# Shift rows of a two-pass softmax: one transpose and one masked write per quad of heads

## The chip, the cores and the metric

One Trainium2 chip, all eight cores. Each core runs the same program on its own quarter of one of the two batches; the cores don't talk to each other. The time is the device time in microseconds of the slowest core. A core has TensorE (PE; its weight loads are listed as PEld), VectorE (DVE), ScalarE (ACT), GpSimd (POOL) and SyncE (SP), which here issues nearly all DMAs. Each engine works through its own instructions in order; semaphores tie them together.

## The reference, cut to what matters

```python
x = x + xattn0(layernorm(x), ctx)                   # single head, width 512
x = x + ffn0(layernorm(x))                          # LoRA experts, gated by row 0
x = x + xattn1(layernorm(x), ctx, ctx, mask)        # 16 heads of depth 32:
#   logits = q @ k.T / sqrt(32) + mask * NEG;  attn = softmax(logits);  out = (attn @ v) @ Wo + bo
x = x + ffn1(x)                                     # 512 -> 128 -> 2048 -> gelu -> 128 -> 512
```

Two batches, 1024 query tokens and 2048 context tokens each, float32. A core owns 256 query tokens (`OWN`), two tiles of 128 (`QT` = 2). The change touches only the third line.

## The kernel before

The program is three stages, which share every engine's queue. `first_stage` (to about 200 us) does the first attention, the LoRA part, and the projections of the second attention: keys (`k`, written to DRAM as a high and a low half), values (`v`) and queries (`query1`). `second_stage` (201 to 312 us) is the 16-head attention. `third_stage` is the output projection and the last feed-forward part.

**Operands.** The 16 heads are taken in four quads of `HPQ` = 4. For a head, `k_aug` holds one column per context token and `q_aug` one per query token. Rows 0 to 95 carry the 32 channels three times, as halves whose products add up to a float32 product (`THREE` in `load_head` and `load_q`). Below them, `q_aug` has two rows for the shift, minus the maximum of the token's scores, split into a high and a low part; `k_aug` has ones there. The last two rows carry the mask (`k_aug`) and ones (`q_aug`). One matmul with 100 rows (`K_ROWS`) so gives score + mask - maximum, and the exponential needs nothing else.

**First pass.** The maximum must be known before. So for each quad 32 tiles of scores (`("tile", u, h, t, n)`: head, query tile, 512 context tokens) are computed with the shift rows at zero (`first` on PE, `score_tile`, L1088) into three PSUM banks in turn, and DVE reduces each to a column of maxima (L1222). A tile may be computed once DVE has read the tile three places before. For quad 0 this happens in the first stage as `early` (L771 on DVE), beside the value projection.

**The turn.** After a quad's last tile, `shift_of` makes 16 columns out of the maxima, a high and a low one for each of 8 blocks (head, query tile); they are columns 96 to 111 of the tile `shift`, [128 tokens, 112], whose first 96 columns are zero (L1166 to L1172). They must come to partitions 96 and 97 of `q_aug`. `turn_shift` does that with eight transposes, one per block, each of a window of 98 columns of `shift` that ends with the block's two (L1252), four into each of two PSUM banks. DVE then copies two partitions x 512 out of each bank (`move_shift`, L1177). The two halves are two items of the first-pass order. For quad 0 the banks are those of the second pass and ScalarE copies the second half (L1136).

**Second pass.** A quad has 16 steps (`g`), one for each 128 context tokens. `second(g)` is four matmuls (L1282), ScalarE takes the exponential (L1143), `values(g)` multiplies it with the values (L1294), and the sums over context go through a pair sum (GpSimd L1119, for the last quad DVE L1183) and matmuls with ones (L1301). Two steps are one period. PE's order within a period is written out by hand: `second(2p)`, first-pass items of place 0, `second(2p+1)`, place 1, the values and sums of the period before (`visit`), place 2. `QUAD1_SLOTS` and `LATER_SLOTS` say how many first-pass tiles of the next quad each place takes. The turn of quad u stands in front of place 0 of the last period of quad u-1, and the first `second` of quad u waits for its copies.

**Loads.** SP issues all this in an order given by `ORDER`. `load_head` (L1053) loads mask rows (L1059), ones (L1060, from the constant tile `rows` in SBUF) and keys (L1063). Ten heads have a slot of their own; the other six reuse slots and load only keys. `load_q_rows` writes zeros and ones under the queries of a quad (L1068), `load_q` (L1072) the queries.

Of the kernel before, what the change touches and what calls it, by code (L numbers as in the profile page):

```python
# [11 lines left out]
ALU = mybir.AluOpType  # L12
# [31 lines left out]
K_SHIFT = 3 * HD  # L44
K_MASK = K_SHIFT + 2
K_ROWS = K_MASK + 2
# [128 lines left out]
def memory(nc, ctx):  # L175
# [14 lines left out]
    m.ones = sb("ones", [P, P])  # L190
    m.rows = sb("rows", [K_ROWS - K_SHIFT, 512])
    m.down_w, m.up_w, m.router = sb("down_w", [P, CT, ER]), sb("up_w", [P, C]), sb("router", [P, CT, E])
# [90 lines left out]
def first_stage(nc, d, s, sh, m, sem):  # L283
# [20 lines left out]
    act_done, dve_done, pool_done, const_ready = sh.act_done, sh.dve_done, sh.pool_done, sh.const_ready  # L304
    early_done, table_loaded = sem("early_done"), sem("table_loaded")
    ring_done, attend_done = sem("ring_done"), sem("attend_done")
    stage_loaded = [sem(f"stage_loaded{i}") for i in range(SLOTS)]
# [126 lines left out]
    def gpsimd(pool):  # L434
# [7 lines left out]
        pool.wait_ge(const_ready, CONSTS - 3)  # L442
        nc.gpsimd.memset(m.rows[0:2, :], 0.0).then_inc(const_ready, 1)
        nc.gpsimd.affine_select(out=ident[:, :], in_=ident[:, :], compare_op=ALU.not_equal, fill=1.0, base=0,
# [4 lines left out]
        for step in ORDER:  # L449
            dve_before = DVE_AT[step] - increments(step)[1]  # L450
            if step[0] == "moments":
                t, _, rows = TILES[step[2]]
                pool.wait_ge(dve_done, dve_before + 2)
                nc.gpsimd.tensor_tensor(rstd[0:rows, t:t + 1], var[0:rows, t:t + 1], power[0:rows, :], ALU.pow
                                        ).then_inc(pool_done, 1)
            elif step[0] == "norm":

# [537 lines left out]
def first_pass_order():  # L995

    beside = [[[], [], []] for _ in range(PERIODS)]
    before = []  # L1000
    for u in range(1, QUADS):
        start = (u - 1) * QP
        tiles = [("tile", u, h, t, n) for h in range(HPQ) for t in range(QT) for n in range(NCH)]
        slots = QUAD1_SLOTS if u == 1 else LATER_SLOTS
        places = [(start + p, place) for p, counts in slots.items() for place, n in enumerate(counts) for _ in range(n)]
        if u == 1:
            before, tiles = tiles[:LED], tiles[LED:]
        assert len(places) >= len(tiles)
        for tile, (p, place) in zip(tiles, places):
            beside[p][place].append(tile)  # L1010
        at = beside[start + TURN_PERIOD][0]
        at[0:0] = [("turn", u, 0), ("turn", u, 1)]
    return before, beside


def second_stage(nc, d, s, sh, m, sem):
# [36 lines left out]
    def load_head(sp, head):  # L1053

        quad, rows, slot = head // HPQ, slice(head % HPQ * HD, (head % HPQ + 1) * HD), head % HEAD_SLOTS
        if head >= HEAD_SLOTS:
            sp.wait_ge(second_done, KT * ((head - HEAD_SLOTS) // HPQ + 1))
        else:
            sp.dma_start(k_aug[slot][K_MASK:K_ROWS, :].bitcast(F32), s["mask"]).then_inc(head_loaded[slot], 16)  # L1059
            sp.dma_start(k_aug[slot][K_SHIFT:K_MASK, :].rearrange("l (n q) -> l n q", n=NCH).bitcast(F32),  # L1060
                         m.rows[2:4, :].unsqueeze(1).to_broadcast([2, NCH, 512])).then_inc(head_loaded[slot], 16)
        for i, half in enumerate((0, 1, 0)):
            sp.dma_start(k_aug[slot][i * HD:(i + 1) * HD, :].bitcast(F32), s["k"][half, quad, rows, :]  # L1063
                         ).then_inc(head_loaded[slot], 16)

    def load_q_rows(sp, u):

        sp.dma_start(q_aug[u][K_SHIFT:K_ROWS, :, :].rearrange("l h q -> l (h q)").rearrange(  # L1068
            "l (n q) -> l n q", q=512).bitcast(F32), m.rows[:, :].unsqueeze(1).to_broadcast(
            [K_ROWS - K_SHIFT, HPQ * OWN // 512, 512])).then_inc(q_rows_loaded[u], 16)  # L1070
# [19 lines left out]

    def shift_rows(u, half, bank):

        return (q_aug[u][K_SHIFT:K_MASK, 2 * half:2 * half + 2, :],
                ps[K_SHIFT:K_MASK, bank, :].rearrange("l (h q) -> l h q", h=2))

# [31 lines left out]
    def scalar(act):  # L1127
        def move_both(u):
            act.wait_ge(values_done, (u + 1) * KT)
            act.wait_ge(sums_done, (u + 1) * QP)  # L1130
            if u > 0:
                act.wait_ge(o_scaled, u)
            nc.scalar.activation(both[:, :], ps[:, BOTH, :], ACT.Copy).then_inc(both_moved, 1)

        act.wait_ge(turn0_done, 2)
        nc.scalar.activation(*shift_rows(0, 1, SECOND[0] + 1), ACT.Copy).then_inc(shift_moved, 1)  # L1136
        for g in range(STEPS):
            act.wait_ge(second_done, g + 1)
            if g >= P_SLOTS:
                act.wait_ge(values_done, g - P_SLOTS + 1)  # L1140
                act.wait_ge(*pair_ready((g - P_SLOTS) // 2))
            at = SECOND[g % 2]
            nc.scalar.activation(probs[g % P_SLOTS][:, :, :].rearrange("p (a b) q -> p a (b q)", a=2),  # L1143
                                 ps[:, at:at + 2, :], ACT.Exp).then_inc(exp_done, 1)
            if g % 2 == 1 and g >= KT:
                u, at = g // KT - 1, g % KT // 2
                if at == MOVE_AT:
                    move_both(u)
                elif at == BIAS_AT:
                    act.wait_ge(o_scaled, u + 1)  # L1150
                    nc.scalar.activation(o_all[:, u, :], o_all[:, u, :], ACT.Identity, bias=m.bv1[:, u:u + 1]
                                         ).then_inc(o_biased, 1)

    def vector(dve):
# [20 lines left out]

        def move_shift(u, half, bank):
            return v.tensor_copy(*shift_rows(u, half, bank))  # L1177

# [35 lines left out]
        def first(x):  # L1214
# [3 lines left out]
            if x[0] == "turn":  # L1218
                move_shift(x[1], x[2], bank).then_inc(first_read, 1)
                return  # L1220
# [6 lines left out]
        dve.wait_ge(turn0_done, 1)  # L1227
        move_shift(0, 0, SECOND[0]).then_inc(shift_moved, 1)
        for x in before:
# [14 lines left out]
    def tensor(pe):  # L1244
        mm = nc.tensor.matmul

        def turn_shift(u, half, bank):

            pe.wait_ge(shift_step, (u + 1) * SHIFT_STEPS)
            for i in range(2 * QT):  # L1250
                at = 2 * (half * 2 * QT + i)
                last = nc.tensor.transpose(ps[0:K_MASK, bank, cols(i)], shift[:, at:at + K_MASK], ident[:, :])  # L1252
            return last

        def first(x):
# [7 lines left out]
            if x[0] == "turn":  # L1263
                last = turn_shift(x[1], x[2], bank)
            else:
# [6 lines left out]
        def second(g):  # L1272
            u, kt = divmod(g, KT)
            if kt == 0 and u > 0:
                pe.wait_ge(first_read, first_at[("turn", u, 1)] + 1)
            if g >= 2:
                pe.wait_ge(exp_done, g - 1)
            else:
                pe.wait_ge(shift_moved, 2)
                pe.wait_ge(sh.act_done, ACT_AT[("v", NCH - 1, CT - 1)])  # L1280
# [53 lines left out]

        for half in range(2):
            turn_shift(0, half, SECOND[0] + half).then_inc(turn0_done, 1)
        for x in before:
# [271 lines left out]
```

## Time and profile before

| | us |
|---|---|
| median of 3 runs | 344.62 (344.35 to 344.66) |
| profiled execution | 345.44 |
| its span, slowest core (6) | 343.7 |
| spans of the eight cores | 341.9 to 343.7 |
| PE busy | 328.9 (96%) |
| DVE busy | 222.9 (65%) |
| ACT busy | 150.3 (44%) |
| POOL busy | 115.8 (34%) |

The span runs from the first to the last instruction of a core. Busy time of PE counts overlapping matmuls once, so a busy PE isn't one at its peak. Where a row gives a start and a duration, both are in microseconds from the span's start. The transposes and the copies behind them lie at 201, 229, 259 and 288 us.

### The profile page before, as it was taken

Reading aid. Unit: us, or ns where it says so; the run is one execution under the profiler, and the core shown is the slowest. Engines: PE = TensorE matmul, PEld = TensorE weight load, DVE = VectorE, ACT = ScalarE, POOL = GpSimd, SP = SyncE. Lnnn points to the kernel's source line nnn. Section 1 sums busy time; section 2 is a strip of 40 time slices with the busy share of each in tenths; the row PEclk is TensorE's granted clock in tenths of the full one; section 3 lists DMA queues with packets and bytes.
Section 4 is the critical chain, followed back from the end, with each engine's and each line's share of the span. In section 5 each row is a group of like instructions: output and inputs, shape, how many; then the busy total and the mean of one; then the engine's idle time right before and its main releaser. Section 6 shows DMA issues by size and latency. Waiting matters only on the chain.

```text
span 343.7 us, 6345 instructions; the slowest of 8 cores (341.9 to 343.7 us)
## 1 busy us (share of the span) xinstructions
PE 328.9 (96%) x2401; PEld 259.3 (75%) x2401; DVE 222.9 (65%) x383; ACT 150.3 (44%) x235; POOL 115.8 (34%) x94
## 2 busy tenths in 40 slices
PE   1999999999998999999999999999999999999896
PEld 1898989898898988677888776667667666564695
DVE  5573845588739672634558888887876984785411
ACT  1473414404836261041321144556555565982363
POOL 5030301000892252560300007557657757200400
PEclk9999999999999999999999999999999999999999
DMA  7999998595999389430725118009504970000001
GB/s 187 310 320 278 146 250 287 158 199 90 132 206 240 88 196 235 93 85 0 166 73 130 50 51 190 9 13 230 130 0 125 292 231 2 0 2 2 2 15 48
DMA packets 23214, 45.18 MB, mean 131 GB/s; under 512 B 4618, under 2 KB 7690, under 8 KB 21500
## 3 DMA queue, kind: packets, MB, share of 16 engines
q1 hardware_dynamic: 22892, 44.76, 53.2%
q8 instruction: 20, 0.33, 0.4%
q14 instruction: 10, 0.08, 0.1%
q10 hardware_dynamic: 292, 0.01, 0.1%
HBM read 34.03 MB, written 8.93 MB: 125 GB/s over the span
## 4 chain that ended last, share of the span: by engine, by line
PE 85%; DMA 6%; DVE 6%; POOL 1%; ACT 1%; issue 1%; DVEq 0%
PE ps L164 21%; PE ps L903 12%; PE ps L1088 9%; PE ps L1294 9%; PE ps L1282 8%; PE ps L863 7%; DMA stage<-in_wv0T 5%; PE ps L1301 4%; DVE part_max L1222 3%; PE ps L880 3%; PE ps L1496 2%; PE ps L1490 2%; PE ps L1460 2%; PE ps L937 2%; PE ps L835 1%; DVE inverse L1197 1%
## 5 line engine op out<-in xcount | busy, mean ns | idle before, releaser
L1143 ACT ACTIVATE exps<-ps 128x1024 f32<-128x1024 f32 x64 | 62.9, 1024 | 40.6 <-PE ps L1282 40.6
L1119 POOL TENSOR_TENSOR pair_sum<-exps,exps 128x1024 f32<-128x1024 f32 x24 | 57.3, 2386 | 66.8 <-ACT exps L1143 66.8
L1222 DVE TENSOR_REDUCE part_max<-ps 128x1 f32<-128x512 f32 x96 | 61.2, 680 | 13.7 <-PE ps L1088 13.4
L1088 PE MATMUL ps<-k_aug,q_aug 100*128 100x512 f32 x128 | 48.2, 430 | 0.8 <-DVE part_max L1222 0.7
L903 PE MATMUL ps<-w_kv,ctxT 128*128 128x512 f32 x192 | 48.5, 396 | 0.0
L164 PE MATMUL ps<-ctxT,w_kv 128*128 128x512 f32 x192 | 45.0, 392 | 0.0
L903 PEld LDWEIGHTS ps<-w_kv,ctxT 128*128 128x128 f32 x192 | 35.8, 188 | 8.5 <-issue 0.5
L1282 PEld LDWEIGHTS ps<-q_aug,k_aug 100*128 100x128 f32 x256 | 36.9, 188 | 6.8 <-ACT exps L1143 2.1
L164 PEld LDWEIGHTS ps<-ctxT,w_kv 128*128 128x128 f32 x192 | 35.6, 188 | 7.3
L1282 PE MATMUL ps<-q_aug,k_aug 100*128 100x256 f32 x256 | 40.4, 286 | 0.0
L1294 PE MATMUL ps<-exps,v_sb 128*32 128x256 f32 x512 | 34.4, 385 | 0.0
L1088 PEld LDWEIGHTS ps<-k_aug,q_aug 100*128 100x128 f32 x128 | 23.0, 188 | 14.9 <-DVE part_max L1222 10.9
L574 ACT ACTIVATE v_sb<-ps 128x512 f32<-128x512 f32 x16 | 9.6, 597 | 48.1 <-PE ps L903 48.0
L571 ACT ACTIVATE k_part<-ps,bk 128x512 fp32r<-128x512 f32 x16 | 10.9, 688 | 32.7 <-PE ps L164 27.3
L164 PEld LDWEIGHTS ps<-folded,ctxT 128*128 128x128 f32 x192 | 23.4, 189 | 0.2
L164 PE MATMUL ps<-folded,ctxT 128*128 128x258 f32 x192 | 23.5, 282 | 0.0
L723 DVE SCALAR_TENSOR_TENSOR k_part<-ps,bk,k_part 128x512 fp32r<-128x512 f32 x16 | 11.8, 740 | 17.9 <-ACT k_part L571 16.7
L771 DVE TENSOR_REDUCE early_max<-ps 128x1 f32<-128x1024 f32 x16 | 19.5, 1224 | 5.2 <-PE ps L1088 5.2
L1294 PEld LDWEIGHTS ps<-exps,v_sb 128*32 128x32 f32 x512 | 13.5, 109 | 12.4 <-issue 5.4
L937 PE MATMUL ps<-exps_high,ctx_high 128*128 128x258 f32 x64 | 18.3, 286 | 1.2 <-DVE ctx_low L744 1.2
L937 PE MATMUL ps<-exps_high,ctx_low 128*128 128x258 f32 x64 | 18.1, 282 | 0.0
L937 PE MATMUL ps<-exps_low,ctx_high 128*128 128x258 f32 x64 | 18.0, 282 | 0.0
(197 smaller groups left out, 498.3 us busy)
## 6 DMA issues: line engine op xcount, KB each, us to landing
k_aug<-scratch_k SPq DMA_DIRECT2D x48, 256.0 KB
scratch_k<-k_part SPq DMA_DIRECT2D x32, 256.0 KB, 7.8
stage<-in_ctxT SPq DMA_DIRECT2D x4, 1024.0 KB, 16.4
stage<-in_ctx SPq DMA_DIRECT2D x4, 1024.0 KB, 8.9
q_aug<-q_part SPq DMA_DIRECT2D x48, 32.0 KB, 1.9
w_q_v<-in_wq0T SPq DMA_DIRECT2D x4, 256.0 KB, 6.7
w_k<-in_wk SPq DMA_DIRECT2D x1, 1024.0 KB, 10.0
stage<-in_wk SPq DMA_DIRECT2D x1, 1024.0 KB, 13.0
```

Source lines behind the costliest of these rows:

```text
L164: last = nc.tensor.matmul(out, w, x, start=(k == 0), stop=(k == len(pairs) - 1))
L771: v.tensor_reduce(m.early_max[:, i // 2, i % 2:i % 2 + 1], ps[:, at:at + 2, :].rearrange("p n k -> p (n k)"), AX_X, ALU.max).then_inc(dve_ ...
L863: last = mm(out, w, x, start=(k == 0), stop=(k == len(pairs) - 1))
L903: last = mm(out, w, x, start=(j == 0), stop=(j == len(pairs) - 1))
L937: last = mm(ps[:, c, 0:NT], rows[a][:, k, cols(c)], exps[b][:, k, :], start=(n + k + i == 0), stop=(n == NCH - 1 and k == CT - 1 and i == ...
L1088: return nc.tensor.matmul(out, q_aug[u][:, h, cols(t)], k_aug[(u * HPQ + h) % HEAD_SLOTS][:, n * 512:(n + 1) * 512], start=True, stop=True)
L1119: nc.gpsimd.tensor_tensor(pair_sum[j % 2][:, :, :], probs[2 * j % P_SLOTS][:, :, :], probs[(2 * j + 1) % P_SLOTS][:, :, :], ALU.add).then_ ...
L1143: nc.scalar.activation(probs[g % P_SLOTS][:, :, :].rearrange("p (a b) q -> p a (b q)", a=2), ps[:, at:at + 2, :], ACT.Exp).then_inc(exp_do ...
L1222: v.tensor_reduce(part_max[:, h * QT + t, n:n + 1], ps[:, bank, :], AX_X, ALU.max).then_inc(first_read, 1)
L1282: last = mm(ps[:, SECOND[g % 2] + h // 2, h % 2 * OWN:(h % 2 + 1) * OWN], k_aug[(u * HPQ + h) % HEAD_SLOTS][:, cols(kt)], q_aug[u][:, h, : ...
L1294: last = mm(ps[h * HD:(h + 1) * HD, BOTH, 0:OWN], v_sb[kt // CT][:, kt % CT, (u * HPQ + h) * HD:(u * HPQ + h + 1) * HD], probs[g % P_SLOTS ...
L1301: last = mm(ps[h * HD:(h + 1) * HD, bank, at:at + OWN], ones[:, 0:HD], exps[:, h, :], start=begin, stop=end, skip_group_check=True)
```

## The change

The query operand gets 16 shift rows (`SHIFT_ROWS`), 96 to 111, instead of two, and the key operand 16 rows of ones; the mask rows move to 112 and 113, so an operand has 114 rows. The whole tile `shift` is transposed at once: rows 96 to 111 of the result hold the high and low parts of all eight blocks. Block n of the queries may only see rows 96 + 2n and 97 + 2n. So one DVE instruction per quad writes all eight blocks, reading the transposed tile once per block and multiplying it with a mask `block`, [row, block], which is one on those two rows and zero elsewhere. GpSimd makes the mask once, at the step `("query", 0)` of the first stage. A turn is one item of the first-pass order, and ScalarE has no part in turn 0.

```diff
-K_MASK = K_SHIFT + 2
+SHIFT_ROWS = 2 * HPQ * QT
+K_MASK = K_SHIFT + SHIFT_ROWS
 K_ROWS = K_MASK + 2
...
-    m.rows = sb("rows", [K_ROWS - K_SHIFT, 512])
+    m.rows = sb("rows", [2 * HD, 512])
+    m.block = sb("block", [P, HPQ * QT])
...
-        nc.gpsimd.memset(m.rows[0:2, :], 0.0).then_inc(const_ready, 1)
+        nc.gpsimd.memset(m.rows[0:SHIFT_ROWS, :], 0.0).then_inc(const_ready, 1)
...
+            elif step == ("query", 0):
+                nc.gpsimd.memset(m.block[:, :], 1.0).then_inc(block_made, 1)
+                pool.wait_ge(block_made, 1)
+                nc.gpsimd.affine_select(out=m.block[:, :], in_=m.block[:, :], compare_op=ALU.is_ge, fill=0.0,
+                                        base=-K_SHIFT, pattern=[[-2, HPQ * QT]], channel_multiplier=1
+                                        ).then_inc(block_made, 1)
+                pool.wait_ge(block_made, 2)
+                nc.gpsimd.affine_select(out=m.block[:, :], in_=m.block[:, :], compare_op=ALU.is_ge, fill=0.0,
+                                        base=K_SHIFT + 1, pattern=[[2, HPQ * QT]], channel_multiplier=-1
+                                        ).then_inc(block_made, 1)
...
-        at = beside[start + TURN_PERIOD][0]
-        at[0:0] = [("turn", u, 0), ("turn", u, 1)]
+        beside[start + TURN_PERIOD][0].insert(0, ("turn", u))
...
-                         m.rows[2:4, :].unsqueeze(1).to_broadcast([2, NCH, 512])).then_inc(head_loaded[slot], 16)
+                         m.rows[HD:HD + SHIFT_ROWS, :].unsqueeze(1).to_broadcast([SHIFT_ROWS, NCH, 512])
+                         ).then_inc(head_loaded[slot], 16)
...
-            "l (n q) -> l n q", q=512).bitcast(F32), m.rows[:, :].unsqueeze(1).to_broadcast(
+            "l (n q) -> l n q", q=512).bitcast(F32), m.rows[0:K_ROWS - K_SHIFT, :].unsqueeze(1).to_broadcast(
...
-    def shift_rows(u, half, bank):
-        return (q_aug[u][K_SHIFT:K_MASK, 2 * half:2 * half + 2, :],
-                ps[K_SHIFT:K_MASK, bank, :].rearrange("l (h q) -> l h q", h=2))
+    def shift_rows(u, bank):
+        blocks = [SHIFT_ROWS, HPQ * QT, P]
+        return (q_aug[u][K_SHIFT:K_MASK, :, :].rearrange("r h (t q) -> r (h t) q", t=QT),
+                ps[K_SHIFT:K_MASK, bank, 0:P].unsqueeze(1).to_broadcast(blocks),
+                m.block[K_SHIFT:K_MASK, :].unsqueeze(2).to_broadcast(blocks))
...
-        act.wait_ge(turn0_done, 2)
-        nc.scalar.activation(*shift_rows(0, 1, SECOND[0] + 1), ACT.Copy).then_inc(shift_moved, 1)
...
-        def move_shift(u, half, bank):
-            return v.tensor_copy(*shift_rows(u, half, bank))
+        def move_shift(u, bank):
+            return v.tensor_tensor(*shift_rows(u, bank), ALU.mult)
...
         dve.wait_ge(turn0_done, 1)
-        move_shift(0, 0, SECOND[0]).then_inc(shift_moved, 1)
+        dve.wait_ge(sh.block_made, 3)
+        move_shift(0, SECOND[0]).then_inc(shift_moved, 1)
...
-        def turn_shift(u, half, bank):
+        def turn_shift(u, bank):
             pe.wait_ge(shift_step, (u + 1) * SHIFT_STEPS)
-            for i in range(2 * QT):
-                at = 2 * (half * 2 * QT + i)
-                last = nc.tensor.transpose(ps[0:K_MASK, bank, cols(i)], shift[:, at:at + K_MASK], ident[:, :])
-            return last
+            return nc.tensor.transpose(ps[0:K_MASK, bank, 0:P], shift[:, :], ident[:, :])
...
-                pe.wait_ge(first_read, first_at[("turn", u, 1)] + 1)
+                pe.wait_ge(first_read, first_at[("turn", u)] + 1)
...
-                pe.wait_ge(shift_moved, 2)
+                pe.wait_ge(shift_moved, 1)
...
-        for half in range(2):
-            turn_shift(0, half, SECOND[0] + half).then_inc(turn0_done, 1)
+        turn_shift(0, SECOND[0]).then_inc(turn0_done, 1)
```

## Rows read from the trace of the kernel before

**Rows 1.** Shares of the span of the chain that ended last, by engine.

```profile
PE 85%; DMA 6%; DVE 6%; POOL 1%; ACT 1%; issue 1%; DVEq 0%
```

**Rows 2.** Chain pieces around turn 1: start us, us in the chain, what.

```profile
226.57 1.00 PE ps L1294 x16
...
228.90 0.88 PE ps L1252 x8
...
230.73 1.00 PE ps L1294 x16
...
233.99 1.00 PE ps L1294 x16
```

**Rows 3.** Timeline, turn 0: start us, us, engine, line, operation, operands, count [idle before].

```profile
200.97 1.03 PE L1252 MATMUL ps<-ident,shift 128*98 128x128 f32 x8
...
201.60 0.70 DVE L1177 CAST q_aug<-ps 2x512 fp32r<-2x512 f32 x1 [0.80 <-PE ps L1252]
...
202.37 7.26 DVE L1222 TENSOR_REDUCE part_max<-ps 128x1 f32<-128x512 f32 x12
202.68 0.54 PEld L1282 LDWEIGHTS ps<-q_aug,k_aug 100*128 100x128 f32 x4
```

**Rows 4.** DVE instructions over 1024 elements: duration ns min/median/max, first and last start.

```profile
L1183 DVE TENSOR_TENSOR pair_sum<-exps,exps x7: 1165/1226/1226, 293.6 to 308.3; 128x1024 f32<-128x1024 f32 x7
...
L771 DVE TENSOR_REDUCE early_max<-ps x16: 1215/1225/1225, 178.0 to 198.9; 128x1 f32<-128x1024 f32 x16
```

**Rows 5.** Timeline around turn 1.

```profile
227.91 2.38 POOL L1119 TENSOR_TENSOR pair_sum<-exps,exps 128x1024 f32<-128x1024 f32 x1 [1.22 <-ACT exps L1143]
...
228.47 0.69 DVE L1222 TENSOR_REDUCE part_max<-ps 128x1 f32<-128x512 f32 x1 [0.87 <-PE ps L1088]
...
231.33 0.35 PEld L1301 LDWEIGHTS ps<-pair_sum,ones 128*32 128x32 f32 x8
...
232.09 0.19 PEld L1088 LDWEIGHTS ps<-k_aug,q_aug 100*128 100x128 f32 x1 [0.41 <-DVE part_max L1222]
```

**Rows 6.** Timeline around turn 3.

```profile
287.60 2.39 POOL L1119 TENSOR_TENSOR pair_sum<-exps,exps 128x1024 f32<-128x1024 f32 x1 [1.44 <-ACT exps L1143]
...
288.14 1.03 ACT L1143 ACTIVATE exps<-ps 128x1024 f32<-128x1024 f32 x1 [0.62 <-PE ps L1282]
...
289.49 1.02 ACT L1143 ACTIVATE exps<-ps 128x1024 f32<-128x1024 f32 x1 [0.32 <-PE ps L1282]
...
290.06 0.35 PEld L1301 LDWEIGHTS ps<-pair_sum,ones 128*32 128x32 f32 x8
...
293.03 0.16 PEld L1301 LDWEIGHTS ps<-pair_sum,ones 128*32 128x32 f32 x8 [0.47 <-POOL pair_sum L1119]
...
293.78 0.60 ACT L1133 ACTIVATE bo<-ps 128x512 f32<-128x512 f32 x1 [0.25 <-issue]
```

**Rows 7.** Timeline of SP's queue at 166 us, and the first early tile on PE.

```profile
166.35 0.65 SPq L1060 DMA_DIRECT2D k_aug<-rows  x1
167.03 1.38 SPq L1063 DMA_DIRECT2D k_aug<-scratch_k  x3
171.21 8.25 SPq L1075 DMA_DIRECT2D q_aug<-q_part  x12
...
177.08 0.42 PEld L1088 LDWEIGHTS ps<-k_aug,q_aug 100*128 100x128 f32 x2
```

**Rows 8.** Query loads (L1075) issued from 172 to 173 us.

```profile
DMA to landing us min/median/max: 3.0/3.0/3.1
```

**Rows 9.** DMA traffic from 166 to 169 us.

```profile
DMA packets 120, 0.72 MB, mean 240 GB/s; under 512 B 32, under 2 KB 32, under 8 KB 32
```

**Rows 10.** Weight loads of 128 and 100 rows: busy us, mean ns, idle before.

```profile
L903 PEld LDWEIGHTS ps<-w_kv,ctxT 128*128 128x128 f32 x192 | 35.8, 188 | 8.5 <-issue 0.5
...
L1088 PEld LDWEIGHTS ps<-k_aug,q_aug 100*128 100x128 f32 x128 | 23.0, 188 | 14.9 <-DVE part_max L1222 10.9
```

**Rows 11.** Timeline of GpSimd after the first norms.

```profile
21.34 1.44 POOL L485 TENSOR_TENSOR w_kv<-stage,w_kv 128x512 fp32r<-128x512 f32 x1 [13.59 <-ACT w_kv L517]
```

More of the change, by code:

```diff
@@ L305, in first_stage @@
     early_done, table_loaded = sem("early_done"), sem("table_loaded")
+    block_made = sh.block_made = sem("block_made")
     ring_done, attend_done = sem("ring_done"), sem("attend_done")
@@ L1218, in first @@
             if x[0] == "turn":
-                move_shift(x[1], x[2], bank).then_inc(first_read, 1)
+                move_shift(x[1], bank).then_inc(first_read, 1)
                 return
@@ L1263, in first @@
             if x[0] == "turn":
-                last = turn_shift(x[1], x[2], bank)
+                last = turn_shift(x[1], bank)
             else:
```

## The prediction, made before the changed kernel ran

> **What bounds the kernel now.** I read four views. The shares of the chain that ended last come first: TensorE (PE) holds 85% of it, VectorE (DVE) and DMA 6% each [rows 1]. A microsecond taken from PE's queue counts, then, unless something else is late just behind it. Next the pieces of that chain around one turn [rows 2]: from the values matmuls at 226.57 to the next at 230.73 is 4.16 us, and from there to 233.99, a period with the same three first-pass tiles and no turn, 3.26 us. Everything between is PE's, piece behind piece, and the eight transposes hold 0.88 us of it. Third, the timeline at each turn, for who else is close [rows 3, 5, 6]. Fourth, SyncE's (SP) queue, since the change also alters DMAs [rows 7].
>
> The 32 transposes stand in four groups of eight, at 201, 229, 259 and 288 us. I call them turns 0 to 3. Turns 1 and 2 look alike (0.88 us in the chain in both, 30 us apart), so one is shown.
>
> **Transposes.** Eight hold 0.88 us, 0.11 us each [rows 2]. Seven of eight go: 0.77 us of PE per turn. One alone lasts about 1.03 - 0.77 = 0.26 us to its end [rows 3].
>
> A transpose streams the 128 columns of ident and costs 0.11 us in this chain. The Trainium skill (TensorE: Matmul & The Clock Gate, Back-to-back issue gap) gives about 81 ns per matmul of 128 columns in a stream of weight loads and matmuls; by it the saving would be 0.57 us per turn. The trace has a duration for the thing itself, so it decides.
>
> **The DVE write.** Two casts of 2x512 (0.70 us one; in turns 1 to 3 DVE does both, in turn 0 ScalarE does the second [rows 3]) become one TENSOR_TENSOR of 16x1024. A two-operand DVE instruction over 1024 elements took 1.226 us with both operands in SBUF, and a reduction of 1024 elements out of PSUM 1.225 us [rows 4]: neither the second operand nor PSUM costs anything there. I take 1.22 us; the lower end is the shortest of these, 1.165. No row has an operand repeated by a zero step. The farthest row for the same operation and length is GpSimd's, 2.38 us [rows 5], and that is the upper end. I stay with 1.22 because those rows are DVE's own.
>
> **Turn 0 (201 us): +0.05.** PE begins the transposes at 200.97, the fourth ends near 201.57 and the cast starts at 201.60. With a single one the write starts near 200.97 + 0.26 + 0.03 = 201.26 and ends at 202.48. The first reduction (L1222) began at 202.37 [rows 3]. One begins 0.085 us before its predecessor's end (12 of them fill 7.26 us, 0.605 each, and each lasts 0.69), so it now begins at 202.40: 0.03 later. DVE then works without a gap until 209.63 with PE waiting on it, so this counts. The first `second` matmuls, released at 202.68, come near 202.54, 0.14 earlier, but what follows them waits for DVE. Taken +0.05; the ends are -0.14 (DVE doesn't decide) and +1.2 (a write of 2.38).
>
> **Turns 1 and 2 (229, 259 us): -0.77 each.** What could be late next [rows 5]? (a) GpSimd's pair sum. Its reader on PE at 231.33 moves to 230.56; the sum is ready at 227.91 + 2.38 = 230.29, earlier by 0.27. (b) The turn's bank. The third tile after the turn (weights at 232.09) needs it read and would come at 231.32. DVE ends the reduction of 228.47 at 229.16, then writes until 230.4: 0.9 us to spare, and the tiles between need only reductions that end by then. (c) The next quad's first `second` needs the same write and stands behind that tile. (d) ScalarE waits for PE before its exponentials there, so it follows. The time isn't taken back later either: where DVE or GpSimd enters the chain it starts on what PE hands it. The ends are -0.77 and -0.28, as in turn 3.
>
> **Turn 3 (288 us): only -0.28.** No first-pass tile fills PE here, and GpSimd is at its heels [rows 6]. The sums at 290.06 need the pair sum that ends at 287.60 + 2.39 = 289.99, so they can move by 0.02 only and the 0.77 us turn into a wait. A second path gains. The exponential of 289.49 follows matmuls that come 0.77 earlier, but can't start before its predecessor ends, 288.14 + 1.03 = 289.17: -0.32. GpSimd's next sum waits for it, and PE's sums at 293.03 for that (0.47 us idle before them), so these come 0.32 earlier. ScalarE's copy at 293.78 starts 0.25 us after its exponentials end, so 0.25 is what is left on its side. Taken -0.28, between -0.24 and -0.77.
>
> **Wider operands.** 114 rows instead of 100 in the contraction: weight loads of 128 and of 100 rows both take 188 ns [rows 10]. Zero at both ends.
>
> **The mask on GpSimd.** One memset and two selects of eight elements behind the last norm of the first group; its next work is at 21.34, after 13.59 us idle [rows 11]. Zero; the added DVE wait at 201 us is met 180 us earlier. Without that cover it would be three short instructions, under 1 us.
>
> **DMAs.** Ten loads of ones grow from 16 to 128 KB and four query ones from 16 to 72 KB, 1.34 MB in all, issued between 119 and 209 us. On SP such a load takes 0.65 us for 8 pieces of 2 KB [rows 7]; it will have 64. The closest place is the pair for heads 6 and 7: it ends at 168.41 and the query loads begin at 171.21, so SP has 2.80 us to spare. Head 0's third query load starts at 172.5 and lands 3.1 us later [rows 8], near 175.6; the first early tile loads weights at 177.08, 1.5 us later. The 0.22 MB added by both heads take 0.22 MB / 240 GB/s = 0.9 us at that stretch's rate [rows 9], if they delay everything behind them. Hidden; the upper end is the last rival.
>
> The Trainium skill (DMA: Bandwidth & Descriptors, Why a DMA increments its semaphore by 16 and not by 1) says that the outermost size decides how many engines a transfer uses: two before, sixteen after. By it the two busiest carry what they carried, and even the 0.9 us would be nearly gone; the sum would be the same.
>
> **Sum.** +0.05 - 0.77 - 0.77 - 0.28 = -1.77 us. The profiled execution took 345.44 us (span 343.7 and 1.7 around it), which gives 343.67. It lies 0.82 above the median of 344.62, so the median should be near 342.9, 0.5% less.
>
> **Rivals.**
> - Every turn gives PE's time (chance 0.10): GpSimd's spans are rough, so the wait in turn 3 may not exist, and turn 0 gives its 0.14. -0.14 - 3 x 0.77 = -2.45: 342.2. Against it: PE's 0.47 us idle behind GpSimd at 293.03.
> - In turns 1 and 2 the time becomes a wait too, as in turn 3 (0.12): 3 x -0.28 + 0.05 = -0.8: 343.8. For it: the 0.27 us between GpSimd's sum and its reader. Against it: tiles fill these periods, and no wait for GpSimd stands there.
> - The write takes 2.38 us because of its zero steps (0.08). Turn 0 then costs 1.2, and in turns 1 and 2 the third tile waits until 229.18 + 2.38 + 0.05 = 231.6, 0.3 each: 1.15 + 0.6 above the forecast, 344.6, no change.
> - Slower (0.08): issuing on SP grows with the pieces, to 0.65 x 8 = 5.2 us. Heads 6 and 7 then hold SP 9.1 us longer, 6.3 beyond its free 2.8. The query loads start at 177.5, head 0 lands near 181.9 instead of 175.6, and PE stands for 4.8 us behind 177.08: 342.9 + 4.8 = 347.7. It decides from 0.65 + (2.8 + 1.5)/2 = 2.8 us per load.
>
> **Numbers.** The forecast has the remaining 0.62, its own range 342.4 to 343.4. Faster by over 0.2% (0.7 us, about what a measurement of this kernel can tell from none): the forecast, the first rival and over half of the second, 0.79. Within 0.2%: the rest of it and most of the third, 0.12. Slower: the fourth and a remainder of the third, 0.09. The range 342.1 to 344.5 takes in the first two rivals and most of the third; the slower case stays outside.
>
> **What would show it.** Four transposes and four DVE writes near 1.22 us in all; values to values over turns 1 and 2 about 3.4 us instead of 4.16; in turn 3 a wait of PE before the sums near 289; the rows load on SP near 0.65 us and no gap on PE at 177. The forecast is wrong if the write lasts over 1.6 us, if SP is late at 171, or if the turn periods stay above 4 us.

## The result, and the profile after

The changed kernel takes 343.22 us (median of 6 runs, 343.06 to 343.35), the kernel before 344.60 (6 runs, 344.35 to 345.03): a ratio of 0.9958, 95% interval 0.9948 to 0.9969, so 1.38 us or 0.4% less. The forecast was 342.9, with 1.77 us of gain.

The profiled execution took 343.34 us (span 341.6, core 3), against 345.44 before: 2.10 us less. Some 0.66 of that is no work of the change: the slowest core came to its first transpose at 200.19 instead of 200.85 (over the eight cores that start lies between 199.0 and 200.9 before, 199.1 and 200.3 after; the means are 199.91 and 199.70). So I read each kernel from the first transpose's weight load to the end of its last output addition. That stretch, called the tail, is 140.52 to 140.60 us on the eight cores before (mean 140.57) and 138.99 to 139.05 after (mean 139.02): 1.55 us less. Later numbers are of the tail. The medians of the whole time give 1.38; the 0.17 between the two is less than the start of the tail varies. The experiments' chips granted TensorE less of its clock (0.95 to 0.97 on one half of the chip, 0.99 on the other), so their whole times don't compare with 343; the tail on the less slowed half repeats (before's with widened operands 140.55 to 140.60 on one chip and 140.57 to 140.58 on another; the changed kernel's again 139.01 to 139.05).

Shares of the profile page of after; its chain still is PE's above all (76%, on a core whose first stages waited more than those of [rows 1]):

```profile
PE 76%; DMA 8%; DVE 7%; ACT 3%; issue 2%; POOL 2%; SPq 1%; DVEq 0%; ACTq 0%; POOLq 0%
```

The new instructions of after by line and form (min/median/max in ns, first and last start):

```profile
L1267 PEld LDWEIGHTS ps<-ident,shift x4: 130/131/131, 200.2 to 286.1; 128*112 128x112 f32 x4
...
L1193 DVE TENSOR_TENSOR q_aug<-ps,block x4: 1229/1230/1231, 200.6 to 286.5; 16x1024 fp32r<-16x1024 f32 x4
...
L1073 SPq DMA_DIRECT2D k_aug<-rows x10: 591/624/792, 119.9 to 207.8; - x10
```

Four transposes, four writes of 1.23 us: operands with zero steps cost what the full ones of [rows 4] cost.

The chain of waits of after around turn 1 (start us, us in the chain, what), which answers [rows 2]:

```profile
226.05 1.00 PE ps L1308 x16
...
228.37 0.11 PE ps L1267
228.48 0.24 PE ps L1102
...
229.43 1.00 PE ps L1308 x16
...
232.69 1.00 PE ps L1308 x16
```

Values to values over the turn is 3.38 us, from 4.16; the period behind it is 3.26 as before. One transpose holds 0.11 us. Turn 2 gives the same (0.76).

Timeline of after at turn 0 (start us, us, engine, line, operation, operands, count [idle before]), for [rows 3]:

```profile
200.19 0.13 PEld L1267 LDWEIGHTS ps<-ident,shift 128*112 128x112 f32 x1 [0.17 <-DVE shift L1188]
...
200.59 1.23 DVE L1193 TENSOR_TENSOR q_aug<-ps,block 16x1024 fp32r<-16x1024 f32 x1 [0.46 <-PE ps L1267]
...
201.18 1.01 PE L1102 MATMUL ps<-k_aug,q_aug 114*128 114x512 f32 x3 [0.63 <-ACT v_sb L588]
201.85 2.48 DVE L1238 TENSOR_REDUCE part_max<-ps 128x1 f32<-128x512 f32 x4
201.88 0.57 PEld L1296 LDWEIGHTS ps<-q_aug,k_aug 114*128 114x128 f32 x4
```

The write starts 0.40 us after the weight load, as forecast, but the first reduction starts 1.26 us after the write, not 1.14: it doesn't begin before the write's end. Before, it began 1.51 us after the first transpose's weights, now 1.66. From these weights to the first values matmul the eight cores took 7.45 to 7.48 us before and 7.61 to 7.64 after: turn 0 costs 0.16.

Timeline of after at turn 3, for [rows 6]:

```profile
285.81 2.39 POOL L1137 TENSOR_TENSOR pair_sum<-exps,exps 128x1024 f32<-128x1024 f32 x1 [1.44 <-ACT exps L1159]
...
286.35 1.94 ACT L1159 ACTIVATE exps<-ps 128x1024 f32<-128x1024 f32 x2 [0.62 <-PE ps L1296]
...
288.25 0.16 PEld L1315 LDWEIGHTS ps<-pair_sum,ones 128*32 128x32 f32 x8 [0.83 <-POOL pair_sum L1137]
...
288.37 2.38 POOL L1137 TENSOR_TENSOR pair_sum<-exps,exps 128x1024 f32<-128x1024 f32 x1 [0.17 <-ACT exps L1159]
...
290.81 0.17 PEld L1315 LDWEIGHTS ps<-pair_sum,ones 128*32 128x32 f32 x8 [0.26 <-POOL pair_sum L1137]
...
291.57 0.60 ACT L1151 ACTIVATE bo<-ps 128x512 f32<-128x512 f32 x1
```

The 0.77 us became a wait: PE stands 0.83 us behind GpSimd at 288.25, where it had none. From GpSimd's start to the second group of sums was 293.03 - 287.60 = 5.43 us and is 290.81 - 285.81 = 5.00. So turn 3 gives 0.43 and not 0.28.

SyncE's (SP's) queue in after, the place of [rows 7]:

```profile
165.97 0.59 SPq L1073 DMA_DIRECT2D k_aug<-rows  x1
166.60 1.71 SPq L1077 DMA_DIRECT2D k_aug<-scratch_k  x3
170.53 8.18 SPq L1089 DMA_DIRECT2D q_aug<-q_part  x12
...
176.41 0.42 PEld L1102 LDWEIGHTS ps<-k_aug,q_aug 114*128 114x128 f32 x2
```

A load of 64 pieces is issued in 0.59 us (median 0.62 over ten), one of 8 took 0.65 [rows 7]. The key loads behind it take 1.71 us instead of 1.38; 2.2 us stay free before 170.53, and the early tile follows PE's work without an idle bracket.

One loss was in no step. The period after turn 1 in which DVE's reciprocals stand lasts 4.47 us from values to values, 4.35 before, and so it is again after turn 2. DVE's timeline there, first before, then after:

```profile
235.89 1.40 DVE L1222 TENSOR_REDUCE part_max<-ps 128x1 f32<-128x512 f32 x2 [1.17 <-PE ps L1088]
237.20 0.54 DVE L1197 RECIPROCAL inverse<-bo 128x64 f32<-128x64 f32 x1
```

```profile
234.59 1.40 DVE L1238 TENSOR_REDUCE part_max<-ps 128x1 f32<-128x512 f32 x2 [1.17 <-PE ps L1102]
236.02 0.55 DVE L1213 RECIPROCAL inverse<-bo 128x64 f32<-128x64 f32 x1
```

Before, the reciprocal starts 0.09 us ahead of the reductions' end (235.89 + 1.40 = 237.29); after, 0.03 behind it (235.99 to 236.02).

Piece by piece, in the means over eight cores: turn 0 +0.16, turn 1 -0.78, reciprocals +0.13, turn 2 -0.77, reciprocals +0.12, turn 3 -0.42 (0.43 by the rows above), together -1.56 against -1.55 measured.

### The profile page after: what moved, and what is told of

It reads as the page before. It is cut to its first block, busy times and chain, and to the rows that moved or that the text cites. A ratio compares the mean times of both kernels' runs of the same rounds, so it can differ in the third digit from the quotient of the medians.

```text
span 341.6 us, 6286 instructions; the slowest of 8 cores (340.4 to 341.6 us)
## 1 busy us (share of the span) xinstructions
PE 326.1 (95%) x2373; PEld 256.1 (75%) x2373; DVE 222.7 (65%) x380; ACT 149.3 (44%) x234; POOL 116.8 (34%) x97
## 4 chain that ended last, share of the span: by engine, by line
PE 76%; DMA 8%; DVE 7%; ACT 3%; issue 2%; POOL 2%; SPq 1%; DVEq 0%; ACTq 0%; POOLq 0%
PE ps L165 15%; PE ps L917 12%; PE ps L1102 9%; PE ps L1308 8%; PE ps L1296 8%; PE ps L877 7%; PE ps L951 5%; DMA scratch_k<-k_part 5%; PE ps L1315 3%; DMA w_k<-in_wk 3%; DVE part_max L1238 3%; PE ps L1509 2%; PE ps L1503 2%; PE ps L1473 2%; DVE inverse L1213 1%
## 5 line engine op out<-in xcount | busy, mean ns | idle before, releaser
L1102 PE MATMUL ps<-k_aug,q_aug 114*128 114x512 f32 x128 | 48.3, 430 | 1.8 <-DVE part_max L1238 0.9
L1296 PEld LDWEIGHTS ps<-q_aug,k_aug 114*128 114x128 f32 x256 | 36.9, 188 | 6.8 <-issue 2.5
L1296 PE MATMUL ps<-q_aug,k_aug 114*128 114x256 f32 x256 | 40.2, 286 | 0.0
L1102 PEld LDWEIGHTS ps<-k_aug,q_aug 114*128 114x128 f32 x128 | 23.0, 188 | 16.1 <-DVE part_max L1238 12.0
```

What stands on the lines that cost most here:

```text
L1102: return nc.tensor.matmul(out, q_aug[u][:, h, cols(t)], k_aug[(u * HPQ + h) % HEAD_SLOTS][:, n * 512:(n + 1) * 512], start=True, stop=True)
L1296: last = mm(ps[:, SECOND[g % 2] + h // 2, h % 2 * OWN:(h % 2 + 1) * OWN], k_aug[(u * HPQ + h) % HEAD_SLOTS][:, cols(kt)], q_aug[u][:, h, : ...
```

## The experiments

My theory was: PE's queue gives the gain in turns 1 and 2, GpSimd takes part of it in turn 3, DVE's write costs a little in turn 0, and the wide operands and their loads cost nothing. The diffs are against the changed kernel, but for the second, which is against the kernel before.

**All eight transposes back, one write.**

```
-            return nc.tensor.transpose(ps[0:K_MASK, bank, 0:P], shift[:, :], ident[:, :])
+            for _ in range(HPQ * QT):
+                last = nc.tensor.transpose(ps[0:K_MASK, bank, 0:P], shift[:, :], ident[:, :])
+            return last
```

> The changed kernel, with eight equal transposes of the whole shift tile where it has one; the DVE write is unchanged. Theory (PE's queue pays 0.11 us per transpose wherever first-pass tiles fill it; turn 3 pays only what GpSimd lets through; in turn 0 the write starts 0.77 us later with PE and DVE both behind it): turns 1 and 2 +0.77 each, turn 3 +0.4, turn 0 +0.77, together +2.7, so 345.9 us against 343.2, slower than the kernel before. Values to values over turn 1 back from 3.38 to 4.16 us. Rival (the gain came from elsewhere, the transposes are hidden): 343.2 to 343.6.

The tail is 141.76 us, 2.72 above the changed kernel's 139.04. Values to values over turn 1 is 4.14 us, turn 0 begins its reductions 0.78 later. Turn 1 in its timeline:

```profile
228.72 0.89 PEld L1268 LDWEIGHTS ps<-ident,shift 128*112 128x112 f32 x8
...
229.90 1.23 DVE L1193 TENSOR_TENSOR q_aug<-ps,block 16x1024 fp32r<-16x1024 f32 x1 [0.65 <-PE ps L1268]
```

Transposes of 112 columns of weights cost 0.11 us each like those of 98. This kernel's tail is 1.18 us longer than before's: its first reduction comes 2.45 us after the first weights, against 1.51 (one 1.23 us write behind eight transposes, where two engines shared two casts), and the reciprocals add 0.12 twice. So seven transposes per turn bring 2.72, and the new write, with its effect on the reciprocals, takes 1.18 of it back.

**The kernel before with the wide operands and loads alone** (its shift stays in two rows, the other fourteen stay zero).

```
+SHIFT_ROWS = 2 * HPQ * QT
+K_PAIR = K_SHIFT + 2
-K_MASK = K_SHIFT + 2
+K_MASK = K_SHIFT + SHIFT_ROWS
```

> The kernel before, with only the operands of the change: 16 shift rows with 16 rows of ones loaded under them, mask rows at 112 and 113, 114 rows in each matmul; still eight windowed transposes and two copies per quad, the other 14 shift rows stay zero. Theory (1.34 MB more DMA and 14 more rows are hidden): 344.6 us, within 0.2 of the kernel before, SP's load of ones near 0.6 us. Rival (the loads delay the first stage or the first tiles): up to +0.9 us, and the start of the turn later than in the kernel before by as much.

> The kernel before with only the wide operands and loads, again, now beside the changed kernel on one chip, as 0.3 us of the first comparison (352.12 against 351.83) was not resolved while the trace showed none behind the first transpose (140.54). Theory (hidden): within 0.3 us of the kernel before, 140.54 again. Rival (the loads cost the first stage 0.3 us): 0.3 over it, with the first transpose later by as much in the mean over the cores.

The tail is 140.55 to 140.60, and in the repetition on another chip 140.57 to 140.58, where before's is 140.52 to 140.60: nothing. The whole time is 352.12 us beside 351.83 for the kernel before on that chip, so a cost of up to about 0.3 us ahead of the first transpose isn't excluded; no wait shows one. The repetition doesn't settle it: its 351.99 us stand beside 350.72 for the changed kernel and 353.87 for the kernel before, whose own runs spread from 351.34 to 365.05.

**Turn 0 shared by three engines.** PE transposes the block form once and four pairs of rows by themselves; DVE writes half, ScalarE the other half beside it. Besides, PE's first two tiles no longer wait for ScalarE's last value copy.

```
-        move_shift(0, SECOND[0]).then_inc(shift_moved, 1)
+        v.tensor_tensor(*half_rows(0, SECOND[0]), ALU.mult).then_inc(shift_moved, 1)
...
+        act.wait_ge(turn0_done, 2)
+        nc.scalar.activation(*pair_rows(0, SECOND[0] + 1), ACT.Copy).then_inc(shift_moved, 1)
...
-                pe.wait_ge(sh.act_done, ACT_AT[("v", NCH - 1, CT - 1)])
+                if bank >= RING_BANK:
+                    pe.wait_ge(sh.act_done, ACT_AT[("v", NCH - 1, CT - 1)])
```

> The changed kernel, with turn 0 shared: after the one transpose PE does four windowed ones for heads 2 and 3, DVE's masked write covers heads 0 and 1 only (512 elements, near 0.7 us), ScalarE copies the rest, and the first two tiles of the second stage don't wait for ScalarE's last value copy. Theory (in turn 0 the length of the DVE write plus the 0.12 us that the first reduction no longer overlaps it sets the start of DVE's unbroken run): the first reduction starts about 0.5 us sooner behind the transposes (1.1 instead of 1.57), total 342.7 us. Rival (PE or ScalarE sets the start instead): no change, 343.2, or slower by the 0.3 that PE's four extra transposes cost.

The tail is 138.50, 0.54 less than the changed kernel. Its timeline at turn 0:

```profile
199.93 0.13 PEld L1282 LDWEIGHTS ps<-ident,shift 128*112 128x112 f32 x1 [0.15 <-DVE shift L1203]
...
200.36 0.70 DVE L1260 TENSOR_TENSOR q_aug<-ps,block 16x512 fp32r<-16x512 f32 x1 [0.47 <-PE ps L1282]
...
200.87 0.59 ACT L1167 ACTIVATE q_aug<-ps 2x512 fp32r<-2x512 f32 x1
...
201.08 2.48 DVE L1253 TENSOR_REDUCE part_max<-ps 128x1 f32<-128x512 f32 x4
```

The first reduction comes 1.15 us after the first weight load instead of 1.66. Here as there it starts when DVE's write has ended, so the length of the write sets turn 0. But the 0.51 is not the write's alone. In the changed kernel PE's first tile waits for ScalarE's copy until 201.18 and ends near 201.65, and the reduction starts at 201.85: with that wait kept, a shorter write would have given about 0.2 at most (an estimate from these two times).

**Two pair sums moved from GpSimd to DVE at turn 3.** The diff is cut to the place where GpSimd gives them up.

```
+POOL_ADDS = POOL_PAIRS - 2
-            if j < POOL_PAIRS:
+            if j < POOL_ADDS:
```

> The changed kernel, with the pair sums of periods 22 and 23 added by DVE (1.23 us each) instead of GpSimd (2.39). Theory (in turn 3 the time that seven transposes leave is lost in PE's waits for GpSimd, 0.34 and 0.2 us by the trace): the wait before the sums of period 22 vanishes and turn 3 gives its full 0.77 instead of 0.42, 342.8 us. Rival (DVE's additions delay its write of the turn, which the next second pass waits for, or ScalarE is next): 343.2 or more.

The tail is 138.52, 0.52 less. Its timeline at turn 3:

```profile
286.00 1.23 DVE L1200 TENSOR_TENSOR pair_sum<-exps,exps 128x1024 f32<-128x1024 f32 x1 [1.05 <-ACT exps L1160]
...
287.25 1.23 DVE L1194 TENSOR_TENSOR q_aug<-ps,block 16x1024 fp32r<-16x1024 f32 x1
...
287.74 0.35 PEld L1316 LDWEIGHTS ps<-pair_sum,ones 128*32 128x32 f32 x8
```

PE's sums at 287.74 have no idle before them. Turn 3 was held by GpSimd, and that is where the rest of its gain had gone.

**The ring of three banks as it was**, with an empty place behind each turn.

```
+    place_of, turns = [], 0
+    for x in first_order:
+        place_of.append(len(place_of) + turns)
+        turns += x[0] == "turn"
-            bank = FIRST[i % len(FIRST)]
+            bank = FIRST[place_of[i] % len(FIRST)]
```

> The changed kernel, with a place left empty behind each turn in the rotation of the three first-pass banks, so that every later tile uses the bank it used before the change (the turn was two items, now one). In the changed kernel the values of the period with the reciprocals come 4.47 us after the ones before them (4.35 before the change), in quads 1 and 2: 0.12 lost each. Theory A (the loss hangs on the banks): 4.35 again, transposes of turn 0 to the end of the last output addition 138.8 instead of 139.04 us, total 343.0. Theory B (it hangs on who released DVE, not on the bank): 4.47 and 139.04, total 343.2.

The tail is 141.07: 2.0 us more, and slower than the kernel before on its chip (ratio 1.0018, 1.0005 to 1.0032). Values to values over turn 1 is 4.40 us. Its timeline there:

```profile
229.40 1.23 DVE L1197 TENSOR_TENSOR q_aug<-ps,block 16x1024 fp32r<-16x1024 f32 x1
229.42 0.19 PEld L1106 LDWEIGHTS ps<-k_aug,q_aug 114*128 114x128 f32 x1 [0.44 <-DVE part_max L1242]
...
230.69 0.19 PEld L1106 LDWEIGHTS ps<-k_aug,q_aug 114*128 114x128 f32 x1 [0.49 <-DVE q_aug L1197]
```

With the empty place the second tile behind the turn needs the turn's bank, and it waits for the 1.23 us write. In the changed kernel it is the third one, at 230.79:

```profile
228.67 1.23 DVE L1193 TENSOR_TENSOR q_aug<-ps,block 16x1024 fp32r<-16x1024 f32 x1
...
230.79 0.19 PEld L1102 LDWEIGHTS ps<-k_aug,q_aug 114*128 114x128 f32 x1 [0.41 <-DVE part_max L1238]
```

The write ends at 229.90, so that tile doesn't wait for it (the 0.41 us are of the weight loads; PE itself is busy with the sums). The reciprocals' period is 4.45 to 4.48 on the eight cores, so the rotation isn't its cause.

**DVE reads the turned rows once more before each write**, into a tile that nobody uses. With 1.23 + 1.23 = 2.46 us it stands for the slow write of the third rival (2.38).

```
+            out, turned, _ = shift_rows(u, bank)
+            v.tensor_reduce(m.unused[K_SHIFT:K_MASK, u, :], turned, AX_X, ALU.max)
```

> The changed kernel, with an extra DVE reduction over the same 16x1024 elements of the turn's bank ahead of each write of the shift rows (its result isn't used), so DVE holds the turn some 1.2 us longer, as a write of 2.4 us would. Theory (the length of the write counts in turn 0 in full, where DVE works without a gap behind it, and only a little in turns 1 and 2, where it has 0.9 us to spare): turn 0 +1.15, turns 1 and 2 +0.3 each, turn 3 up to +0.5 as the next second pass waits for the write; first transpose to last addition 140.8 to 141.3 instead of 139.04. Rival (the spare time holds all of it but turn 0): 140.2. Rival (DVE bounds the turns everywhere): +1.2 in each, 143.8.

The tail is 141.89, 2.85 above the changed kernel, and the ratio to before 1.0029 (1.0017 to 1.0041): slower. These are of core 5. Its timeline at turn 0, and one line of the period behind turn 1:

```profile
201.02 1.23 DVE L1195 TENSOR_REDUCE unused<-ps 16x8 f32<-16x1024 f32 x1 [0.46 <-PE ps L1270]
...
202.26 1.23 DVE L1196 TENSOR_TENSOR q_aug<-ps,block 16x1024 fp32r<-16x1024 f32 x1
...
203.55 0.54 PEld L1299 LDWEIGHTS ps<-q_aug,k_aug 114*128 114x128 f32 x4 [1.32 <-DVE q_aug L1196]
...
233.49 0.19 PEld L1103 LDWEIGHTS ps<-k_aug,q_aug 114*128 114x128 f32 x1 [0.80 <-DVE q_aug L1196]
```

On this core turn 0 costs 1.85 us for 1.23 of DVE, and 1.7 to 1.8 on five others. On cores 6 and 7 it costs 1.24, no more than DVE's own time, and their tails are 141.33 and 141.32. The rest is PE's clock. Three microseconds behind turn 0 on cores 5 and 6:

```profile
core 5: us, PE busy (x) PEld busy (x) DVE busy (x) ACT busy (x) POOL busy (x), PEclk, DMA share, GB/s
206.00:209.00 3.00, 3.00 (x10) 2.34 (x10) 2.63 (x6) 1.56 (x2) 2.02 (x1) 0.50 0.73 165
```

```profile
core 6: us, PE busy (x) PEld busy (x) DVE busy (x) ACT busy (x) POOL busy (x), PEclk, DMA share, GB/s
206.00:209.00 3.00, 2.90 (x15) 1.86 (x13) 3.00 (x6) 2.05 (x2) 1.80 (x1) 1.00 0.51 87
```

Cores 0 to 5 were granted half the clock, 1.2 GHz, for 3.4 us each, and cores 6 and 7 the full 2.4 GHz. Ahead of that PE had stood idle for the write, 1.01 us on core 5 and 0.94 on core 6; why only one of them lost its clock no run shows. Nothing of the kind appears in the tail of the other kernels on the cores compared. Turns 1 and 2 cost 0.42 each, turn 3 0.18, on all cores. So DVE's longer write by itself costs 2.28 (1.24 + 0.42 + 0.42 + 0.18 by its pieces), and the lower clock up to 0.6 more.

**Turn 0 shared and the pair sums moved, together.**

> The changed kernel, with turn 0 shared between DVE and ScalarE (as in the run before with that change alone) and the pair sums of periods 22 and 23 on DVE. Theory: the two gains lie 85 us apart and add up, 0.54 and 0.52 us: first transpose to last addition 138.0 us, total 342.2, 0.7% under the kernel before. Rival (one shared resource, DVE): only the larger of both, 138.5.

The tail is 137.96, against 138.50 and 138.52 with one of them: the gains add. The ratio to the kernel before on that chip is 0.9924 (0.9911 to 0.9937), 346.23 us beside 348.87. That beats both kernels: 0.8% less than before, where the change alone gave 0.4%.

**Both, and the old ring of banks.**

> As the one before (turn 0 shared, two pair sums on DVE), with the old rotation of banks too. Theory A for the rotation: 137.75 us from the first transpose to the last addition, total 341.9. Theory B: 138.0, total 342.2.

The tail is 140.06, 4.41 us over turn 1, and the whole time 0.9989 of before's (0.9977 to 1.0001): the old ring takes 2.1 us here as it takes 2.0 alone, and the reciprocals' period is 4.45 to 4.48 here too.

**The write in two halves, each an item of the first pass**, so that there are as many items as before. Each item makes the transpose too, so there are two per turn.

```
-        beside[start + TURN_PERIOD][0].insert(0, ("turn", u))
+        beside[start + TURN_PERIOD][0][0:0] = [("turn", u, 0), ("turn", u, 1)]
```

> The changed kernel, with a turn as two items again: each makes the one transpose of the whole shift tile (two per quad) and a masked write of half the blocks (512 elements). Theory (with three banks every tile waits for the read three items before, so a second item puts the tiles behind the turn closer to DVE): the first tile behind the turn waits for the reduction before it, the second for the first half's write; turns 1 and 2 cost 3.38 + 0.11 + 0.3 = 3.8 us from values to values. Turn 0 +0.1. In the period with the reciprocals 4.35 instead of 4.47 if the 0.12 depends on the number of first-pass items, 4.47 if not. First transpose to last addition 139.8 (139.6 with the 0.12 back twice) against 139.04. Rival (one item or two is all the same): 139.3.

The tail is 140.14, 0.3 above what I expected; values to values over turn 1 is 3.87 us, and the reciprocals' period 4.46 to 4.48. DVE in its timeline, at turn 1 and at the first reciprocal:

```profile
229.44 1.31 DVE L1192 TENSOR_TENSOR q_aug<-ps,block 16x512 fp32r<-16x512 f32 x2
...
235.85 1.39 DVE L1237 TENSOR_REDUCE part_max<-ps 128x1 f32<-128x512 f32 x2 [1.17 <-PE ps L1102]
237.27 0.55 DVE L1212 RECIPROCAL inverse<-bo 128x64 f32<-128x64 f32 x1
```

Two writes of 0.70 us fill 1.31: the second begins 0.09 before the first ends. The number of items is not the cause of the reciprocals' loss either. Over turn 1 the kernel takes 3.87 - 3.38 = 0.49 us more; 0.11 of it is the second transpose, so the second item costs about 0.38.

**DVE's program moved by three small memsets** early in the kernel, and the changed kernel again on the same chip.

```
+        for i in range(3):
+            v.memset(m.unused[:, i:i + 1], 0.0)
```

> The changed kernel, with three memsets of one element per row at the very start of DVE's program, where it is idle; everything behind them stands three instructions later. Theory (the 0.12 us in the periods with the reciprocals, 4.47 instead of 4.35, depends on where the instructions stand in DVE's program): 4.35 in one or both quads, first transpose to last addition 138.8 to 138.9. Rival (it doesn't): 4.47 twice and 139.04.

> The changed kernel itself, on the same chip as the three others. Theory: 0.4% under the kernel before; 139.04 us from the first transpose to the last addition; the distance to the kernel with wide operands only is what the turns give, 1.5 us. Rival (part of the gain is lost to the loads in the first stage): the distance to the kernel with wide operands is larger than that to the kernel before by 0.3.

The tails are 139.06 and 139.01, the reciprocals' period 4.47 to 4.48 in both. Three more instructions ahead change nothing.

**What was left of the reciprocals.** Every kernel that multiplies by the mask shows 4.45 to 4.48 us, every one without it 4.34 to 4.35. The lines above have a pattern that I had not looked for. Where an instruction has nothing else to wait for, DVE starts it 0.08 to 0.09 us ahead of the end of the one before if both work on the same partitions: a reduction behind a reduction, the second of two half writes, and in the kernel before the reciprocal behind a reduction. It starts 0.01 to 0.03 behind the end where they change between partitions from 0 and the shift rows, which begin at partition 96: a reduction behind a write (200.59 + 1.23 = 201.82, then 201.85; 0.07 behind the cast of [rows 3]). The reductions read only PSUM. So the last SBUF operand that DVE read before the first reciprocal is the shift parts at partition 0 in the kernel before, and the mask at partition 96 after; the later reciprocals follow one another's operand and start 0.08 to 0.09 early again in both kernels.

The traces hold one more case. At the end of turn 3's quad, DVE adds a pair of exponentials, read from SBUF at partition 0, between the masked write and the first reciprocal. After, on DVE:

```profile
291.57 1.23 DVE L1199 TENSOR_TENSOR pair_sum<-exps,exps 128x1024 f32<-128x1024 f32 x1 [3.87 <-ACT exps L1159]
292.71 1.78 DVE L1213 RECIPROCAL inverse<-bo 128x64 f32<-128x64 f32 x4
```

This first reciprocal starts 0.09 ahead of the sum's end (291.57 + 1.23 = 292.80). So with another SBUF operand read in between, the masked write doesn't delay the reciprocal, on any core; in the two earlier quads seven reductions lie between them, and the delay is there.

The Trainium skill (VectorE: DVE Perf Modes, Two Vector instructions with no wait between them) has this as a model: an instruction is held until all earlier ones have finished if an input starts in another group of 32 partitions than the first input of the last instruction that read the same memory, or its output in another than the last one written there. All the pairs shown here follow it, for SBUF and PSUM apart. By it the reciprocals behind turns 1 and 2 are held, 0.12 us each, the one behind turn 3 is not, and the first reduction behind each write is. No experiment changes a partition or resets the operand by itself; the account fits every pair shown, and it was not tried.

## Why the prediction was right or wrong

- **Transposes, 0.77 us of PE per turn**: right. 0.78 and 0.77 came in turns 1 and 2, and putting them back costs 2.72 in four turns.
- **The DVE write, 1.22 us**: right, 1.23.
- **Turn 0, +0.05**: mis-sized; +0.16. The step took the 0.085 us by which a reduction starts before the end of another reduction, and applied it to a reduction behind a write. The rows quoted said otherwise: the cast of 201.60 and 0.70 us ends at 202.30, and the reduction starts at 202.37 [rows 3].
- **Turns 1 and 2, -0.77 each**: right in themselves. What the step says of the bank, that the third tile has 0.9 us to spare, holds: after turn 1 the write ends at 229.90 and that tile's weights load at 230.79, and with the bank one tile nearer the wait is there, 1.0 us per turn. But "the time isn't taken back later either" is wrong: each gives 0.12 to 0.13 back at the next reciprocals.
- **Turn 3, -0.28**: the mechanism is right, the size was off. I had the second exponential start only when its predecessor ended; the two take 1.94 us back to back, not 2 x 1.03, so GpSimd's next sum comes 0.43 earlier and not 0.32. The 0.28 I took was lower still, because I held the gain to the 0.25 us that ScalarE's copy had left: after, that copy (291.57) follows the exponentials with no idle time, and the gain was 0.43 all the same. The full 0.77 comes only with GpSimd out of the way: 0.42 + 0.52 = 0.94 with that experiment, which also takes GpSimd's next waits away.
- **Wide operands, the mask, the DMAs: nothing**: right as far as the runs tell; the tail is unchanged, and ahead of it up to 0.3 us isn't excluded. Over how many DMA engines the loads were spread no run here shows.
- **The rivals.** Every turn gives PE's time: refuted by the 0.83 us wait in turn 3. A wait in turns 1 and 2 too: refuted by 3.38. The slow write: it didn't come, and I had underpriced it: I wrote 344.6, no change, and a kernel with 1.23 us more in each write is slower. The price of 1.2 for turn 0 was right as far as DVE goes (1.24 on the two cores with a full clock); turns 1 and 2 cost 0.42 each and not 0.3, turn 3 0.18 where I had nothing, and on six of eight cores PE's clock fell to half behind turn 0, which took 0.5 to 0.6 more. SP's issue growing with the pieces: refuted, 0.62 us for 64.

The sum of the terms was -1.77, and the tail gives -1.55: turn 0 and the two reciprocals took back 0.11 + 0.13 + 0.12, turn 3 gave 0.14 more. That 342.9 came within 0.3 us of 343.22 owes something to luck: misses on both sides cancelled in part.

## What to carry to other kernels

Count a saved instruction of the bounding engine only where that engine is the one that waits last: of four equal savings here two came whole but for 0.12 us each at the reciprocals, one was eaten by a longer write, one turned partly into a wait that another engine could take away. When an operand of a DVE instruction comes to lie in another group of partitions, allow for about 0.12 us at each change, also at the next instruction that reads from the same memory; here it showed seven reductions later. And with a ring of banks count from the long reader to the item that comes back to its bank: one item more or less between them was worth 0.4 to 1.0 us per turn here. A wait that is put in front of PE can also cost clock behind it, as it did on six cores here, so compare the granted clock before a loss is put down to the wait.

## What the runs showed of the hardware

- A TENSOR_TENSOR of 16x1024 with one operand repeated by a zero step from PSUM and the other from SBUF takes 1.230 us, as one of 128x1024 without repetition does (1.226 [rows 4]).
- Two exponentials of 128x1024 back to back take 1.94 us together, 1.03 each alone.
- SyncE needs 0.62 us to issue a load of 64 pieces, and needed 0.65 for 8.
- DVE starts an instruction 0.08 to 0.09 us ahead of the end of its predecessor in a run of reductions, and 0.03 behind it where a reduction on partitions from 0 follows a write on partitions from 96.
- With a wait of about 1 us in front of PE, the granted clock fell from 2.4 to 1.2 GHz for 3.4 us on six of eight cores of one execution, and the work in that stretch took 0.5 to 0.6 us longer.
